# Weights loaded beside phase A, two images ahead instead of four, half a gather for the last tile, image stores earlier in the queue

## The chip, the cores and the metric

The kernel runs on one core of a Trainium2 chip. The metric is the device time of one execution in microseconds (us). A core has TensorE (matmuls, called PE in the profile, its weight loads PEld), VectorE (DVE), ScalarE (ACT), GpSimd (POOL) and SyncE (SP), which here only issues DMAs. Every engine runs its own instructions strictly in order; semaphores order them against each other.

## The reference, cut to what matters

64 images of 3x224x224 are cut into 196 patches of 768 values each. In outline:

```python
h = patches @ W_lin.T + b_lin                    # with a class token: 197 tokens of D = 192
h = h + attention(layernorm(h))                  # linear attention: (q k^T) v / sqrt(D), no softmax
x = layernorm(h)
y = shared_mlp(x)
for i in range(16):                              # experts
    f = (x * pe[i]) @ gate_w + gate_b            # 192 features for each token
    weight, idx = top_k(f, 96)                   # sorted
    weight = softmax(weight)
    y = y + expert_mlp_i(take(x, idx) * weight)
out = h + mlp(layernorm(y))
```

That is 64 x 197 = 12,608 rows. In each row, for each of 16 experts, the upper half of 192 features is sorted out and gathered. The sort takes most of VectorE's time, the gather (as one-hot matmuls) most of TensorE's, ScalarE's and GpSimd's.

## The kernel before

**Phase A** (`phase_a`, lines 127 to 434) embeds the first `LEAD = PER_STEP = 4` images and computes their attention and second layernorm, stage by stage over all four, and stores h, x and x split in three bf16 parts to scratch tensors in DRAM (lines 234 to 236). Its own weights come first on SyncE (L203 to L208), then zeros for the padding rows (L220 to L223), then the patches (L214). GpSimd splits x (L251 to L266).

**The block of constants** (lines 633 to 696) then loads 18 weight tensors (L637, some 7.4 MB), five small inputs (L638 to L641) and a bias row sixteen times (L643), and computes the experts' gate weights (`gatew`, L673). It starts when phase A's engines have all finished, and TensorE waits in it for all of these loads.

**The loop** runs over k = 0 to 100. There are 99 tiles of 128 rows, and iteration k sorts tile k (`sorts`, on VectorE), gathers tile k-1 (`gathers`, k from 1 to 99) and finishes tile k-2 (`finishes`, k from 2 to 100). Iterations 0 to 2, 59, 60, 99 and 100 are written out; 3 to 58 and 61 to 98 are two hardware loops of two iterations each. The iteration that sorts tile k is called tile k here.

Within an iteration the order on TensorE, ScalarE and GpSimd is written out by hand in rounds r = 0 to 50. `UNITS = 48` rounds make one gather: 3 parts of the features by 16 groups of 8 tokens. A round broadcasts the indices of a group (`pair`, L859 and L860), ScalarE turns them into one-hot marks (L1117), TensorE picks candidates (L871, from `xbd`), ScalarE copies them (L1123), GpSimd keeps the right ones (L1321), and TensorE adds them to `acc` three rounds later (`accumulate`, L884). After each part ScalarE evicts `acc` (L1129, rounds 19, 35 and 48) and GpSimd multiplies by the softmax weights (L1311). Between these stand the 18 blocks of the MLPs (16 experts and 2 halves of the shared one: `hidden` L913 or L920, silu L1220 and L1221, product L1316, `down` L932), the gate products for the next tile (L848), the final layernorm and MLP (L940 to L959), and, while images are left, one image.

**One image in each of the first 60 iterations** (`with_image`, `INSIDE = 60`): the embedding at round 0 (`embed`, L968 and L969; ScalarE copies it out of PSUM to `h_i`, `keep_rows`, L1146), then layernorm, q, k, v, memory, attention at round 24, and the second layernorm; GpSimd splits the rows at rounds 32 to 35 (L1349 to L1355). Before `keep_rows` overwrites `h_i` for the next image, ScalarE waits until the six stores of the image before have landed (`s_io`). On ScalarE, `keep_rows` stands between the marks of round 0 and those of round 1.

**SyncE's queue** has one fixed order in iteration k: x of the next tile (L790), the third part's index terms (L780 and L781), x and h for the tiles in work (L796, L800), the first part's terms, the output store (L806), the patches of the next image (L757), the second part's terms (`place_terms(k, 1)`, which waits for ScalarE's cast of round 42, L1109 and L1111), then `load_diagonal` twice (L751, 2 x 24 small DMAs into `xbd`; the second half waits for the last candidates of the gather), and last `store_image` (L766 to L768), which waits for GpSimd's split.

VectorE waits in an iteration for the exponentials' sums (L1416), for an image's deviations (L1474) and for the deviation of the finished tile (L1420, computed by ScalarE at round 24). ScalarE waits for VectorE's sort before it converts the third part's indices (`float_index`, L1102, after `nmax`, L1409), just ahead of round 0.

Of the kernel before, what the change touches and what calls it, by code (L numbers as in the profile page):

```python
# [15 lines left out]

# [13 lines left out]
D = 192  # L30
# [31 lines left out]
PER_STEP = 4  # L62
# [23 lines left out]
EVICT_ROUNDS = [19, 35, UNITS]  # L86
NORMALISE_ROUNDS = [11, 13, 15, 17]
# [39 lines left out]
def phase_a(nc, t, h1_dram, x2_dram, parts_dram):  # L127

    with ExitStack() as ctx:
# [70 lines left out]
        with nc.Block() as block:  # L200
            @block.sync
            def _(sp):
# [23 lines left out]
                load(0)  # L226

# [211 lines left out]
def phase_b(nc, t, h1_dram, x2_dram, parts_dram, out):  # L439

    with ExitStack() as ctx:
# [7 lines left out]
        gatew = sb("gatew", [HALF + 1, 2, E * D])  # L449
        w_gu = sb("w_gu", [K, E, 2 * D])  # L450
        w_dn = sb("w_dn", [HALF, E, 2, D])
        ws_gu = sb("ws_gu", [HALF, 2, 2 * SI])
        ws_dn = sb("ws_dn", [HALF, SHARED, 2, D])
        m1 = sb("m1", [HALF, 2, D])
        m2 = sb("m2", [HALF, 2, D])
        m2b = sb("m2b", [1, D])
        cols = sb("cols", [HALF, 6])
        ident = sb("ident_b", [128, 128])
        pick = sb("pick", [128, GROUPS // 2, 128], BF16)
        gather = sb("gather", [128, 2 * 128 - GROUP])  # L460
        slot_bias = sb("slot_bias", [128, 1])
# [35 lines left out]
        wlin = sb("wlin_b", [128, PC, D])  # L497
        row_kind = sb("row_kind", [2, 2, CHUNK[0]])
        row_base = sb("row_base", [2, D])
        wq = sb("wq_b", [HALF, 2, D])  # L500
        bq = sb("bq_b", [HALF, 2])
        wkv = sb("wkv_b", [HALF + 1, 2, 2 * D])
# [17 lines left out]
        def bank(name, n=1):  # L520
# [8 lines left out]
        s_w = sem("b_weights")  # L529
# [66 lines left out]
        loads = [  # L596
            (w_gu[:], t["w_gu"]), (w_dn[:], t["w_dn"]), (ws_gu[:], t["ws_gu"]), (ws_dn[:], t["ws_dn"]),
            (m1[:], t["m1"]), (m2[:], t["m2"]), (m2b[:], t["m2b"]), (cols[:], t["cols"]), (ident[:], t["ident"]),
            (pick[:], t["pick"]), (gather[:], t["gather"]), (slot_bias[:], t["slot_bias"]),
            (wlin[:], t["w_lin"].rearrange("(c p) n -> p c n", p=128)), (row_kind[:], t["row_kind"]),  # L600
            (row_base[:], t["row_base"]), (wq[:], t["wq"].rearrange("(c p) n -> p c n", p=HALF)),
            (bq[:], t["bq"]), (wkv[:], t["wkv"].rearrange("c p n -> p c n")),
        ]
        N_W = 16 * len(loads)

# [20 lines left out]
        with ExitStack():  # L626
# [18 lines left out]

# [91 lines left out]
        with nc.Block() as block:  # L737
            @block.sync
            def _(sp):
# [43 lines left out]
                def body(k, parity):  # L783
# [29 lines left out]
                    if with_image(k):  # L813
                        store_image(k)
                load_patches(0)
                steps(sp, body)
                sp.wait_ge(s_out, 16 * TILES)

            @block.tensor
            def _(pe):  # L820
# [32 lines left out]
                def broadcast(k, u):  # L853

                    c, half, grp = u // GROUPS, u % GROUPS // 8, u % 8
                    if u % GROUPS == 0:
# [6 lines left out]
                def candidates(k, u, parity):  # L863

                    done = UNITS * (k - 1)
                    if u in (0, GROUPS // 2):
# [3 lines left out]
                    for m in range(SPLIT):  # L870
                        mm = nc.tensor.matmul(p_cand[:, u % 2, :],  # L871
                                              xbd[:, m, u % GROUPS].rearrange("p a b -> p (a b)"),
# [3 lines left out]
                def accumulate(k, u):  # L876

                    grp = u % GROUPS
                    if grp == 0:

                        wait(pe, s_ev, PARTS * (k - 1) + u // GROUPS)
# [3 lines left out]
                                     start=grp == 0, stop=grp == GROUPS - 1).then_inc(s_acc, 1)  # L885
# [193 lines left out]
            def _(act):  # L1079
# [45 lines left out]
                def evict(k, c):  # L1125

                    act.wait_ge(s_acc, UNITS * (k - 1) + GROUPS * (c + 1))
# [67 lines left out]
                def body(k, parity):  # L1195
                    p = 1 - parity
                    if gathers(k):
                        float_index(k - 1, PARTS - 1)
                    for r in range(UNITS + 1):
                        if gathers(k):  # L1200
                            if r < UNITS:
# [3 lines left out]
                            if r:  # L1205
                                copy_candidates(k, r - 1)
                            if r in EVICT_ROUNDS:
                                evict(k, EVICT_ROUNDS.index(r))
# [71 lines left out]
            def _(pool):  # L1280
                def body(k, parity):
# [101 lines left out]
                    for u in range(UNITS + 1):  # L1383
# [8 lines left out]
                        if gathers(k):  # L1392
                            if u:
                                keep(u - 1)
                            if u in NORMALISE_ROUNDS:
                                normalise(NORMALISE_ROUNDS.index(u))
                            if u in EVICT_ROUNDS:
                                weigh(EVICT_ROUNDS.index(u))
# [82 lines left out]
def build(nc, t, out):  # L1481
# [3 lines left out]
    phase_a(nc, t, h1_dram, x2_dram, parts_dram)  # L1485
    phase_b(nc, t, h1_dram, x2_dram, parts_dram, out)
# [70 lines left out]
```

## Time and profile before

| what | us |
|---|---|
| median of 3 executions (17914.12 to 17920.44) | 17914.78 |
| the profiled execution, its own time | 17910.74 |
| its span, first to last instruction | 17908.9 |
| phase A | 0 to 108.7 |
| constants | 108.7 to 168.5 |
| first gates and tile 0 | 168.5 to 356.4 |
| tiles 1 and 2 | 356.4 to 698.8 |
| tiles 3 to 60 | 698.8 to 11184.7 |
| tiles 61 to 98 | 11184.7 to 17730.1 |
| iterations 99 and 100 | 17730.1 to 17908.9 |

The stretches begin where VectorE computes `nmax` of the tile that it has just sorted (L1409), which is its first instruction in an iteration. Busy shares over the span: VectorE 95%, TensorE 86%, ScalarE 67%, GpSimd 53%. The DMA engines are busy for some 8%. A load of `patches_b` is 591.0 KB and lands after 3.8 us in the median; an image's six stores are 517 KB together; each DMA into `xbd` is 3.0 KB.

A row of the timeline gives start, duration, engine, line, operation, output<-inputs, shape and count, and in brackets the engine's idle time before it with what released it; SPq is SyncE issuing DMAs. A row by windows gives the stretch, its length, the busy time (with instructions) of PE, PEld, DVE, ACT and POOL, the granted TensorE clock as a share of full speed, the DMA share and GB/s.

### The profile page before, as it was taken

How to read it: one execution, taken by the hardware profiler on the slowest of the kernel's cores; microseconds unless marked ns; L12 is line 12 of the kernel's file. 1: busy time of each engine (PE TensorE's matmuls, PEld its weight loads, DVE VectorE, ACT ScalarE, POOL GpSimd, SP SyncE). 2: the span in 40 equal slices, each digit the busy share in tenths (PEclk: the TensorE clock that was granted, in tenths of full speed). 3: DMA queues.
4: the chain of work that ended last, by engine and by line, in shares of the span. 5: the costliest groups of instructions: out<-in, count | busy, mean ns of one | idle time of the engine just before them, and what ended most of it. 6: DMA issues, size and time to landing. Idle time of an engine off the chain costs nothing.

```text
span 17908.9 us, 331871 instructions
## 1 busy us (share of the span) xinstructions
PE 15319.5 (86%) x67520; PEld 9060.1 (51%) x67520; DVE 16973.5 (95%) x92624; ACT 11956.7 (67%) x21916; POOL 9435.0 (53%) x9194
## 2 busy tenths in 40 slices
PE   4888888888888888888888888888888888888888
PEld 2555555555555555555555555445444454444445
DVE  6999999999999999999999999999999999999996
ACT  2666676666666666666666666666666666666666
POOL 1555555555555555555555555555555555555555
PEclk6999999999999999999999999999999999999999
DMA  1000000000000010101000000000000000000000
GB/s 41 21 18 20 19 20 19 20 20 19 21 19 21 17 22 17 22 17 22 17 21 18 20 19 17 14 14 12 14 14 14 15 12 14 14 14 14 12 14 11
DMA packets 750830, 317.62 MB, mean 18 GB/s; under 512 B 583923, under 2 KB 663635, under 8 KB 748179
## 3 DMA queue, kind: packets, MB, share of 16 engines
q1 hardware_dynamic: 748371, 291.80, 7.9%
q8 instruction: 693, 11.35, 0.3%
q14 instruction: 1766, 14.47, 0.3%
HBM read 91.59 MB, written 44.14 MB: 8 GB/s over the span
## 4 chain that ended last, share of the span: by engine, by line
DVE 39%; PE 35%; ACT 9%; issue 7%; SPq 5%; POOL 3%; DMA 1%; ACTq 0%; POOLq 0%; DVEq 0%; another core or an unknown queue 0%
DVE idx L1434 14%; DVE g L1445 13%; DVE w L1431 11%; PE acc L884 10%; PE p_cand L871 7%; SPq L751 4%; PE p_h L920 4%; PE p_misc L848 3%; PE p_y L932 3%; PE pair L859 3%; PE pair L860 2%; ACT w L1213 2%; ACT marks L1117 2%; ACT cand L1123 1%; POOL squares L1291 1%
## 5 line engine op out<-in xcount | busy, mean ns | idle before, releaser
L1321 POOL TENSOR_TENSOR cand<-marks,cand 128x512 f32<-128x512 bf16 x4752 | 5511.4, 1162 | 6254.9 <-ACT cand L1123 6249.0
L1434 DVE FIND_INDEX8 idx<-w,g 128x8 uint16<-128x192 f32 x19008 | 6458.1, 352 | 0.0
L1117 ACT ACTIVATE marks<-pair,slot_bias 128x1024 bf16<-128x1024 f32 x4752 | 5278.7, 1111 | 1269.9 <-PE pair L860 1254.3
L1445 DVE MATCH_REPLACE8 g<-w,g 128x192 f32<-128x192 f32 x17424 | 5839.8, 343 | 0.0
L1431 DVE MAX8 w<-g 128x8 f32<-128x192 f32 x19008 | 5791.7, 346 | 0.0
L884 PE MATMUL acc<-cand,gather 128*128 128x512 f32 x9504 | 4942.1, 604 | 591.5 <-ACT gat L1129 305.8
L871 PE MATMUL p_cand<-marks,xbd 128*128 128x512 bf16 x14256 | 4005.6, 391 | 0.0
L1123 ACT ACTIVATE cand<-p_cand 128x512 f32<-128x512 f32 x4752 | 2817.7, 593 | 17.3 <-PE p_cand L871 17.3
L884 PEld LDWEIGHTS acc<-cand,gather 128*128 128x128 f32 x9504 | 1800.0, 193 | 1459.5 <-POOL cand L1321 439.0
L859 PE MATMUL pair<-terms,pick 128*128 128x512 bf16 x4752 | 1887.4, 397 | 607.4 <-ACT marks L1117 497.9
L871 PEld LDWEIGHTS p_cand<-marks,xbd 128*128 128x128 bf16 x14256 | 1427.1, 100 | 1802.2 <-issue 231.7
L920 PEld LDWEIGHTS p_h<-gwt,w_gu 96*96 96x96 f32 x12672 | 1556.3, 163 | 799.7 <-issue 796.4
L848 PE MATMUL p_misc<-gatew,xt 96*128 96x384 f32 (+1 forms) x3196 | 1326.2, 541 | 716.1 <-ACT gwt L1137 658.1
L860 PE MATMUL pair<-terms,pick 128*128 128x512 bf16 x4752 | 1872.9, 394 | 72.5 <-issue 72.5
L920 PE MATMUL p_h<-gwt,w_gu 96*96 96x128 f32 x12672 | 1645.8, 272 | 1.3 <-ACT act L1221 0.7
L932 PEld LDWEIGHTS p_y<-w_dn,act 96*128 96x128 f32 x6336 | 1132.0, 192 | 770.6 <-issue 744.7
L1316 POOL TENSOR_TENSOR act<-act 96x256 f32<-96x256 f32 x1782 | 1289.8, 724 | 367.7 <-ACT act L1221 367.1
L1220 ACT ACTIVATE act<-p_h 96x256 f32<-96x256 f32 x1782 | 677.6, 380 | 1174.0 <-PE p_h L920 1011.7
L1434 DVE MATCH_VALUE_LOAD idx<-w,g 128x8 f32 x19008 | 1385.3, 73 | 0.0
L1445 DVE MATCH_VALUE_LOAD g<-w,g 128x8 f32 x17424 | 1340.0, 77 | 0.0
L932 PE MATMUL p_y<-w_dn,act 96*128 96x192 f32 x6336 | 1303.2, 327 | 0.9 <-POOL act L1316 0.9
L848 PEld LDWEIGHTS p_misc<-gatew,xt 96*128 96x128 f32 (+1 forms) x3196 | 637.7, 209 | 1049.7 <-ACT gwt L1137 679.0
(154 smaller groups left out, 12537.5 us busy)
## 6 DMA issues: line engine op xcount, KB each, us to landing
terms<-digits SPq DMA_DIRECT2D x594, 128.0 KB, 2.3
terms<-squares SPq DMA_DIRECT2D x594, 128.0 KB, 2.3
xbd<-parts_scratch SPq DMA_DIRECT2D x4752, 3.0 KB
patches_b<-in_patches SPq DMA_DIRECT2D x60, 591.0 KB, 3.8
xin<-x_scratch SPq DMA_DIRECT2D x100, 96.0 KB, 2.0
xsh<-x_scratch SPq DMA_DIRECT2D x99, 96.0 KB, 2.1
h1t<-h_scratch SPq DMA_DIRECT2D x99, 96.0 KB, 2.0
out_rows<-res SPq DMA_DIRECT2D x99, 96.0 KB, 1.7
```

Source lines behind the costliest of these rows:

```text
L848: mm = nc.tensor.matmul(p_misc[:, 0:2 * D], xt[0:HALF + f, f, :], gatew[0:HALF + f, f, 2 * q * D:2 * (q + 1) * D], start=f == 0, stop=f == 1)
L859: nc.tensor.matmul(pair[:, 0, :], pick[:, grp, :], terms[c][:, half, 0, :], start=True, stop=True)
L871: mm = nc.tensor.matmul(p_cand[:, u % 2, :], xbd[:, m, u % GROUPS].rearrange("p a b -> p (a b)"), marks[u % RING][:, 0, :], start=m == 0, ...
L884: nc.tensor.matmul(acc[:, :], gather[:, first:first + 128], cand[u % DEEP][:], start=grp == 0, stop=grp == GROUPS - 1).then_inc(s_acc, 1)
L920: mm = nc.tensor.matmul(p_h[0:HALF, m * 128:(m + 1) * 128], w_gu[:, e, m * HALF:(m + 1) * HALF], gwt[(e // BATCH) % 2][:, e % BATCH, :], s ...
L932: mm = nc.tensor.matmul(p_y[:, 0:D], act_s[b % 2][:, 0, f * 128:(f + 1) * 128], wd, start=b == 0 and f == 0, stop=b == BLOCKS - 1 and f == 1)
L1117: nc.scalar.activation(marks[u % RING][:], pair[:], ACT.Relu, bias=slot_bias[:], scale=-1.0).then_inc(s_hot, 1)
L1123: nc.scalar.activation(cand[u % DEEP][:], p_cand[:, u % 2, :], ACT.Copy).then_inc(s_cs, 1)
L1321: nc.gpsimd.tensor_tensor(cand[u % DEEP][:], marks[u % RING][:, 1, :], cand[u % DEEP][:], ALU.mult).then_inc(s_kept, 1)
L1431: nc.vector.max(tops[i], feats[i]).then_inc(s_sort, 1)
L1434: op = nc.vector.max_index(idx[:, 2 * pair + i, 8 * r:8 * r + 8], tops[i], feats[i])
L1445: nc.vector.match_replace(feats[i], tops[i], feats[i], LOWEST).then_inc(s_sort, 1)
```

## The change

1. The weights of the loop are allocated ahead of phase A (`allocate_weights`), and their 18 loads are issued in phase A, behind the load of its patches. The block of constants no longer issues them; it still waits for them.
2. `PER_STEP` and with it `LEAD` go from 4 to 2, so `INSIDE` goes from 60 to 62: two images more pass through the loop, and its first hardware loop runs over iterations 3 to 60.
3. In iteration 99, which gathers the last tile (64 rows, half a tile), the gather has 24 rounds instead of 48; evictions stand at rounds 11, 19 and 24, normalisations at rounds 5 to 8. The MLP blocks keep their rounds.
4. `store_image(k)` moves in SyncE's queue from the end of the iteration to just behind the load of the next patches, ahead of `place_terms(k, 1)` and both `load_diagonal`.

```diff
-PER_STEP = 4
+PER_STEP = 2
...
-EVICT_ROUNDS = [19, 35, UNITS]
-NORMALISE_ROUNDS = [11, 13, 15, 17]
+def groups_of(k):
+    return GROUPS // 2 if isinstance(k, int) and k == TILES else GROUPS
+def evict_rounds(k):
+    n = groups_of(k)
+    return [n + LAG, 2 * n + LAG, PARTS * n]
+def normalise_rounds(k):
+    first, step = (11, 2) if groups_of(k) == GROUPS else (5, 1)
+    return [first + step * j for j in range(E // BATCH)]
...
                 load(0)
+                for dst, src in held.loads:
+                    sp.dma_start(dst, src).then_inc(held.loaded, 16)
...
-                    for dst, src in loads:
-                        sp.dma_start(dst, src).then_inc(s_w, 16)
                     sp.dma_start(pos_w, t["pos_w"]).then_inc(s_pe, 16)
...
                     if with_image(k) and not (isinstance(k, int) and k == INSIDE - 1):
                         load_patches(k + 1)
+                    if with_image(k):
+                        store_image(k)
                     if sorts(k):
                         place_terms(k, 1)
                         load_diagonal(k, 0)
                         load_diagonal(k, 1)
-                    if with_image(k):
-                        store_image(k)
                 load_patches(0)
                 steps(sp, body)
                 sp.wait_ge(s_out, 16 * TILES)
+                sp.wait_ge(s_bd[1], 16 * SPLIT * GROUP * TILES)
...
                 def body(k, parity):
+                    n = PARTS * groups_of(k)
                     for r in range(UNITS + LAG):
                         if gathers(k):
-                            if r < UNITS:
+                            if r < n:
                                 broadcast(k, r)
-                            if 1 <= r < UNITS + 1:
+                            if 1 <= r < n + 1:
                                 candidates(k, r - 1, parity)
-                            if r >= LAG:
+                            if LAG <= r < n + LAG:
                                 accumulate(k, r - LAG)
```

ScalarE's and GpSimd's rounds are bounded in the same way.

## Rows read from the trace of the kernel before

**Rows 1.** The page, part 4: shares of the chain that ended last

```profile
DVE 39%; PE 35%; ACT 9%; issue 7%; SPq 5%; POOL 3%; DMA 1%; ACTq 0%; POOLq 0%; DVEq 0%; another core or an unknown queue 0%
```

**Rows 2.** View by windows: all later image tiles; tiles 33; 34; 61 and 62

```profile
698.80:11184.70 10485.90, 9173.40 (x40883) 5485.41 (x40881) 9934.93 (x54229) 7233.87 (x13429) 5669.99 (x5671) 0.95 0.09 19
6125.80:6305.00 179.20, 156.47 (x699) 93.51 (x698) 171.25 (x936) 124.89 (x232) 96.44 (x97) 0.95 0.09 20
6305.00:6487.00 182.00, 159.13 (x715) 95.38 (x714) 171.34 (x935) 124.97 (x233) 99.25 (x100) 0.96 0.09 19
11184.70:11528.90 344.20, 292.53 (x1276) 169.81 (x1276) 341.65 (x1866) 228.15 (x408) 181.58 (x168) 0.93 0.07 14
```

**Rows 3.** View of waits over the image tiles: total us, times, longest

```profile
ACT h_i L1146 <- DMA parts_scratch<-parts_b: 544.4, 55, 11.7
DVE rstd_b L1420 <- ACT sd_b L1252: 239.1, 57, 4.4
DVE rtotal L1416 <- ACT w L1213: 145.5, 56, 4.1
```

**Rows 4.** Timeline, ScalarE, start of tiles 0, 33, 34 (start, us, engine, what)

```profile
206.53 0.33 ACT L1146 ACTIVATE h_i<-p_misc 99x192 f32<-99x192 f32 x1 [6.86 <-PE p_misc L969]
...
6141.49 0.33 ACT L1146 ACTIVATE h_i<-p_misc 99x192 f32<-99x192 f32 x1 [7.52 <-DMA parts_scratch<-parts_b]
...
6321.14 0.33 ACT L1146 ACTIVATE h_i<-p_misc 99x192 f32<-99x192 f32 x1 [11.15 <-DMA parts_scratch<-parts_b]
```

**Rows 5.** Timeline, TensorE, end of the embedding in tiles 0, 33, 34

```profile
205.93 0.56 PE L969 MATMUL p_misc<-row_base,row_kind 2*98 2x192 f32 x2
...
6138.47 0.56 PE L969 MATMUL p_misc<-row_base,row_kind 2*98 2x192 f32 x2
...
6313.25 0.56 PE L969 MATMUL p_misc<-row_base,row_kind 2*98 2x192 f32 x2
```

**Rows 6.** Timeline, SyncE's queue, end of tile 33

```profile
6288.95 0.48 SPq L780 DMA_DIRECT2D terms<-digits  x1
...
6300.10 16.08 SPq L751 DMA_DIRECT2D xbd<-parts_scratch  x31
...
6318.91 0.33 SPq L768 DMA_DIRECT2D parts_scratch<-parts_b  x1
```

**Rows 7.** Timeline, GpSimd, last split of tile 33's image

```profile
6265.91 1.05 POOL L1355 TENSOR_TENSOR parts_b<-qt_rest,parts_b 99x192 bf16<-99x192 f32 x2
```

**Rows 8.** Timeline of phase A, and a window of it

```profile
35.00 0.62 DVE L381 TENSOR_TENSOR h<-pa,base 99x192 f32<-99x192 f32 x2 [3.20 <-PE pa L285]
...
42.80 0.62 DVE L381 TENSOR_TENSOR h<-pa,base 99x192 f32<-99x192 f32 x2 [3.28 <-PE pa L285]
...
85.77 1.21 POOL L251 TENSOR_TENSOR parts<-x,zeros 99x192 bf16<-99x192 f32 x2 [84.79 <-DVE x L370]
...
49.50:76.00 26.50, 26.47 (x119) 20.73 (x120) 6.17 (x14) 6.87 (x16) 0.00 (x0) 0.88 0.00 1
```

**Rows 9.** A window of the weights' transfer, then the timeline around it

```profile
120.00:130.00 10.00, 0.00 (x0) 0.00 (x0) 0.00 (x0) 0.00 (x0) 0.00 (x0) 0.50 1.06 236
...
108.74 0.33 SPq L637 DMA_DIRECT2D w_gu<-in_w_gu  x1
...
146.38 4.78 SPq L643 DMA_DIRECT2D gatew<-in_gate_b  x16
...
156.44 1.44 PE L690 MATMUL p_misc<-cand 96*16 96x192 f32 x4 [76.10 <-DMA gatew<-in_gate_b]
```

**Rows 10.** Timeline, TensorE, the last two iterations

```profile
17802.08 1.91 PE L913 MATMUL p_h<-xst,ws_gu 96*96 96x128 f32 x16
...
17876.25 0.61 PE L902 MATMUL p_misc<-ident_b,w 128*96 128x128 f32 x4 [1.53 <-POOL w L1311]
...
17879.81 1.11 PE L920 MATMUL p_h<-gwt,w_gu 96*96 96x128 f32 x8 [0.74 <-ACT act L1221]
...
17881.66 1.11 PE L920 MATMUL p_h<-gwt,w_gu 96*96 96x128 f32 x8
```

More of the change, by code:

```diff
@@ L15 @@
 from contextlib import ExitStack
+from dataclasses import dataclass
 import concourse.bass as bass
@@ L124, in wait, with allocate_weights, sb, phase_a @@
     engine.wait_ge(semaphore, value)
-def phase_a(nc, t, h1_dram, x2_dram, parts_dram):
+@dataclass
+class Weights:
+    gatew: object
+    w_gu: object
+    w_dn: object
+    ws_gu: object
+    ws_dn: object
+    m1: object
+    m2: object
+    m2b: object
+    cols: object
+    ident: object
+    pick: object
+    gather: object
+    slot_bias: object
+    wlin: object
+    row_kind: object
+    row_base: object
+    wq: object
+    bq: object
+    wkv: object
+    loaded: object
+    loads: list
+def allocate_weights(nc, ctx, t):
+    def sb(name, shape, dt=F32):
+        return ctx.enter_context(nc.sbuf_tensor(name, shape, dt))
+    gatew = sb("gatew", [HALF + 1, 2, E * D])
+    w_gu = sb("w_gu", [K, E, 2 * D])
+    w_dn = sb("w_dn", [HALF, E, 2, D])
+    ws_gu = sb("ws_gu", [HALF, 2, 2 * SI])
+    ws_dn = sb("ws_dn", [HALF, SHARED, 2, D])
+    m1 = sb("m1", [HALF, 2, D])
+    m2 = sb("m2", [HALF, 2, D])
+    m2b = sb("m2b", [1, D])
+    cols = sb("cols", [HALF, 6])
+    ident = sb("ident_b", [128, 128])
+    pick = sb("pick", [128, GROUPS // 2, 128], BF16)
+    gather = sb("gather", [128, 2 * 128 - GROUP])
+    slot_bias = sb("slot_bias", [128, 1])
+    wlin = sb("wlin_b", [128, PC, D])
+    row_kind = sb("row_kind", [2, 2, CHUNK[0]])
+    row_base = sb("row_base", [2, D])
+    wq = sb("wq_b", [HALF, 2, D])
+    bq = sb("bq_b", [HALF, 2])
+    wkv = sb("wkv_b", [HALF + 1, 2, 2 * D])
+    loads = [
+        (w_gu[:], t["w_gu"]), (w_dn[:], t["w_dn"]), (ws_gu[:], t["ws_gu"]), (ws_dn[:], t["ws_dn"]),
+        (m1[:], t["m1"]), (m2[:], t["m2"]), (m2b[:], t["m2b"]), (cols[:], t["cols"]), (ident[:], t["ident"]),
+        (pick[:], t["pick"]), (gather[:], t["gather"]), (slot_bias[:], t["slot_bias"]),
+        (wlin[:], t["w_lin"].rearrange("(c p) n -> p c n", p=128)), (row_kind[:], t["row_kind"]),
+        (row_base[:], t["row_base"]), (wq[:], t["wq"].rearrange("(c p) n -> p c n", p=HALF)),
+        (bq[:], t["bq"]), (wkv[:], t["wkv"].rearrange("c p n -> p c n")),
+    ]
+    loaded = ctx.enter_context(nc.semaphore("b_weights"))
+    return Weights(gatew, w_gu, w_dn, ws_gu, ws_dn, m1, m2, m2b, cols, ident, pick, gather, slot_bias, wlin, row_kind, row_base, wq, bq, wkv, loaded, loads)
+def phase_a(nc, t, h1_dram, x2_dram, parts_dram, held):
     with ExitStack() as ctx:
@@ L446, in sem @@
             return ctx.enter_context(nc.semaphore(name))
[L449 to L461, printed above, removed]
+        gatew = held.gatew
+        w_gu = held.w_gu
+        w_dn = held.w_dn
+        ws_gu = held.ws_gu
+        ws_dn = held.ws_dn
+        m1 = held.m1
+        m2 = held.m2
+        m2b = held.m2b
+        cols = held.cols
+        ident = held.ident
+        pick = held.pick
+        gather = held.gather
+        slot_bias = held.slot_bias
+        wlin = held.wlin
+        row_kind = held.row_kind
+        row_base = held.row_base
+        wq = held.wq
+        bq = held.bq
+        wkv = held.wkv
+        s_w, N_W = held.loaded, 16 * len(held.loads)
         ones = sb("ones", [1, 128])
@@ L1484, in build @@
     parts_dram = nc.dram_tensor("parts_scratch", [SPLIT, PADDED, D], BF16, kind="Internal").ap()
[L1485 to L1486 removed]
+    with ExitStack() as ctx:
+        held = allocate_weights(nc, ctx, t)
+        phase_a(nc, t, h1_dram, x2_dram, parts_dram, held)
+        phase_b(nc, t, h1_dram, x2_dram, parts_dram, out, held)
 def kernel(**inputs):
```

55 lines of the change are left out of this document (21 added, 34 removed).

## The prediction

> **What bounds the kernel now.** I read the chain of waits first. VectorE holds 39% of it and TensorE 35% [rows 1], so no single engine bounds the span, and the stretches have to be separated. The view by windows does this [rows 2]. Tiles 61 and 62, without an image, take 344.2 us together, of which VectorE is busy 341.65: there the sort is the bound, at 172.1 us a tile. Tiles 33 and 34, with an image, take 179.2 and 182.0, and VectorE is busy 171.3 in each. Over all of tiles 3 to 60 (58 of them) it is idle for 10485.9 - 9934.9 = 551 us, 9.5 us a tile. So an image costs 180.6 - 172.1 = 8.5 us, and what sets the end of an image tile is the gather chain of TensorE and ScalarE, not the sort.
>
> The view of waits says what VectorE lacks: it waits for ScalarE's deviation of round 24 (239.1 us) and for the exponentials (145.5) [rows 3]. So ScalarE is late from early in the tile. Its own largest wait for a transfer is that of `h_i` for the last image's stores, 544.4 us in 55 waits, 9.9 us each [rows 3]. SyncE's queue explains it: at the end of tile 33 the second part's terms are issued at 6288.95, then the 48 loads of `xbd` until 6316.18, then the six stores, the last at 6318.91, and ScalarE starts `h_i` at 6321.14 [rows 4, 6].
>
> **The stores moved up (tiles 3 to 61).** The stores' input is ready long before: GpSimd ends the split at 6266.96, 22 us ahead of the terms' issue [rows 6, 7]. Moved up, the stores go out in that gap. Their issue takes some 2.8 us (about 0.45 for each; 6316.18 to 6319.24 for six now [rows 6]), and what SyncE is moved past, the terms and the `xbd` loads, waits for ScalarE's cast anyway. The six stores that used to stand ahead of the next x load also leave the end of the iteration, so nothing there becomes later. I price the move on the other DMAs at nothing; if the gap of 22 us were gone, it would cost the 2.8 us of issue plus the lateness of the split.
>
> Not the whole wait of 9.9 us goes, because `h_i` also needs the embedding. In tile 0, where no store is in the way, `h_i` starts 206.53 - 205.93 = 0.60 us after the start of the last embedding matmul [rows 4, 5]. In tile 33 it could so start at 6138.47 + 0.60 = 6139.07 instead of 6141.49, 2.4 us earlier; in tile 34 at 6313.85 instead of 6321.14, 7.3 us earlier [rows 4, 5]. The odd tiles follow a loop's back edge, where TensorE comes late with the embedding, and that hides most of the stall; the even ones don't. The pair gives 9.7 us, 4.85 a tile, and I chose these two tiles because they are near the mean of the others.
>
> Does VectorE let all of it through? The gain is below the 9.5 us a tile that VectorE idles, and below the (239.1 + 145.5) / 57 = 6.7 us for which it waits on the two lines named [rows 3]. After the change a tile takes 180.6 - 4.85 = 175.8 us, still 3.7 above the sort's 172.1. What is late next is then the same chain without its stall: the embedding's 5 us of matmuls between the marks of rounds 0 and 1, and the back edges. Tiles 4 to 59 (56 of them) give 56 x 4.85 = 272 us; in tile 3, which still starts with VectorE as its bound, I count 3 us less, and the last transition is alike. Bounds: 0, if something else on SyncE takes the place of the stall, and 56 x 6.7 = 375.
>
> **Two images more in the loop.** Each turns a tile of 172.1 into one of 175.8: +3.7 us, +7.4 for both. With the stall still there it would be +17. The loop as a whole: 272 - 3 - 7 = 262 us less.
>
> **Two images fewer in phase A.** Each stage runs over the images one after the other, so the work of two goes and the latencies stay. Embedding: the second image's sum starts at 35.00 and the fourth's at 42.80 [rows 8], -7.8. From 49.5 to 76.0 TensorE is busy for 26.47 of 26.5 us with four images' transposes, q, k, v and memory [rows 8]: half, -13.2. The rest up to GpSimd's start at 85.77 (the 6 us from the sums to 49.5 and 9.8 after 76.0) holds per-image work of two layernorms and the attention product; I take -5 of 16 (bounds 0 and -8). GpSimd splits an image in four operations of about 1.2 us each (the first is 1.21 [rows 8]), two images: -9.2. Sum -35 us, bounds -28 and -38.
>
> **The weights beside phase A.** SyncE issues the 18 loads from about 22 us on, behind the patches; nothing on its queue is due before the stores of phase A at some 64 us. They carry 7.4 MB; at 236 GB/s, what their transfer reached with nothing beside it [rows 9], that is 31 us after the patches (1.2 MB, 5 us), so they have landed at about 59 us. In the block of constants TensorE now starts 156.44 - 108.74 = 47.7 us after the first load is issued [rows 9]. Left are the small inputs (four at 0.5) and the sixteen bias rows, 4.8 us of issue, then 156.44 - 151.16 = 5.3 us until the last has landed [rows 9]: 12.5. So -35 us, bounds -28 and -38.
>
> The Trainium skill (DMA: Bandwidth & Descriptors, section "Queues, rings and completion order") says that each DMA engine consumes the descriptors of a ring in order. By this rule the patches, issued first, aren't slowed by the weights, but phase A's stores would queue behind whatever of them hasn't landed. The window in rows 9 leaves 5 us of margin; at half its rate the stores would come 26 us late and this part would give 9 us instead of 35.
>
> **Half a gather in iteration 99.** Rounds 0 to 22 stay, with one eviction more among them (+1). The first shared block starts at 17802.08; the next iteration's first transposes are at 17876.25, 74.2 us later [rows 10]. In between 24 rounds of gather go, while the ten MLP blocks, the final layernorm and the MLP of the tile before stay. In iteration 100 blocks without a gather follow each other in 17881.66 - 17879.81 = 1.85 us [rows 10]. Ten blocks: 18.5; the two shared ones have 16 matmuls for 8, 1.91 us against 1.11, +1.6; table loads, the last eviction, the serial layernorm and MLP and two transpose batches I estimate at 15. Together 35 + 1, so -38 us. Bounds: -30, if the MLP's steps don't overlap with the blocks, and -45.
>
> **Sum.** 262 + 35 + 35 + 38 = 370 us. The profiled execution took 17910.74 us, 1.8 more than its span; 17910.7 - 370 = 17541. It lies 4 us below the median of 17914.78, so the median after should be 17545 us, -2.1%. About 0.2%, 36 us, is what a measurement of this kernel can tell from no change.
>
> **Rivals.**
> - *VectorE becomes the bound of the image tiles.* If the earlier `h_i` also sheds time at the back edges, all 62 image tiles go down to 172.1: 3.7 x 60 = 222 us more, 17323. For it: VectorE is idle 9.5 us a tile. Against it: the embedding and the 2.4 of tile 33 show that at odd tiles most of the wait belongs to TensorE. 4%.
> - *Half of the stall comes back.* Something else in SyncE's order (the next x load, the patches) is late in its place: loop 131 less, 17676. Against it: the x load moves ahead by the stores' 3 us. 9%.
> - *The wait goes but the chain is as long as before*, because another operand of round 0 or 1 is late as well: the loop gives 0 and the two images cost 17: 17914.8 - 108 + 17 = 17824. Against it: TensorE's transposes of round 1 wait for nothing but `h_i`. 6%.
> - *Phase A's stores wait for the weights*, at half the rate of the window in rows 9: +26, 17571. It lies inside the forecast's range and is counted with it, at 8 of its 78 in 100.
> - *The stores block the index terms: slower than before.* SyncE now waits for GpSimd's split ahead of `place_terms(k, 1)`; behind it stand the terms and the 48 loads that the next tile's first candidates need. If the split came after the cast, each us would be a us of every image tile. To eat 370 + 36 us it takes 7 us in each of 59 tiles, from a split that is more than 22 - 3 + 7 = 26 us later than now [rows 6, 7]. 17960 or more. 3%.
>
> **Numbers.** The forecast has 78%. Range 17480 to 17680: low, the parts at their better bounds plus half way to the first rival; high, the second rival. Faster by over 0.2%: 0.96 (all but the last rival and a small rest), within 0.2%: 0.01, slower 0.03.
>
> **What would show it.** In the profile after: no wait of `h_i` for a store, but one for the embedding (L969's counterpart), 4 to 6 us; image tiles of some 176 us in pairs of 351 to 353; VectorE still idle some 4 us in each; phase A ending near 74 us and the first matmul of the constants near 86; the last `nmax` to the end 140 instead of 178.8 us. Wrong if image tiles stay above 178 us, if the terms' issue moves later against the cast, or if phase A's stores wait for the weights.

## The result and the profile after

The changed kernel takes 17402.03 us (median of 4 runs, 17401.48 to 17404.01) against 17914.45 for the kernel before on the same chip: a ratio of 0.9714, 95% interval 0.9697 to 0.973. It is 512 us faster; the forecast was 370 (17545), and 17402 lies below the range of 17480 to 17680. The direction came as forecast, and so did the end of ScalarE's wait for the stores; the size of the loop's gain did not. Executions at a far lower granted clock (one of e8, one of e10, two of the kernel before beside e9 to e12) are left out of every figure here.

First the page of the kernel after, part 4, shares of the chain that ended last; it answers to [rows 1]:

```profile
PE 41%; DVE 39%; ACT 9%; issue 6%; POOL 4%; ACTq 0%; POOLq 0%; DVEq 0%; DMA 0%; another core or an unknown queue 0%
```

SyncE's queue (SPq), 5% of the chain before, is no part of it any more. The view by windows of the kernel after, with the columns of [rows 2] and the same stretches in the same order: tiles 3 to 60, tile 33, tile 34, tiles 61 and 62 (which now carry an image).

```profile
625.24:10715.26 10090.02, 9057.86 (x40937) 5440.24 (x40935) 9927.50 (x54231) 7231.58 (x13456) 5674.75 (x5683) 0.97 0.09 20
5843.19:6016.87 173.68, 155.25 (x699) 93.20 (x698) 171.15 (x936) 124.68 (x232) 96.50 (x97) 0.96 0.09 20
6016.87:6191.12 174.25, 157.31 (x715) 94.50 (x714) 171.19 (x936) 124.71 (x233) 99.24 (x100) 0.97 0.09 20
10715.26:11058.30 343.04, 301.82 (x1359) 178.35 (x1357) 341.97 (x1869) 239.01 (x438) 191.25 (x185) 0.97 0.08 15
```

Tiles 3 to 60 lost 10485.9 - 10090.0 = 395.9 us while VectorE's busy time stayed (9934.93 and 9927.50): its idle time fell from 551 to 162.5 us, from 9.5 to 2.8 a tile. Tile 33 lost 5.5 us and tile 34 7.75; forecast were 2.4 and 7.3. The odd tile is the surprise.

The waits of the kernel after, ScalarE's `h_i` and VectorE's three largest (total us, times, longest us), over the whole span:

```profile
ACT h_i L1216 <- PE p_misc L1038: 276.7, 60, 9.9
...
DVE rstd_b L1491 <- ACT sd_b L1323: 134.7, 29, 66.4
DVE nmax L1480 <- remote: 114.6, 45, 2.8
DVE rdev_i L1545 <- ACT dev_i L1231: 62.0, 57, 1.6
```

Within tiles 3 to 60 alone, the stretch that compares with [rows 3], the wait for `sd_b` fell from 239.1 to 22.2 us:

```profile
DVE rstd_b L1491 <- ACT sd_b L1323: 22.2, 27, 2.2
```

`h_i` waits for no store any more. It waits for the embedding (L1038, L969 before), 4.6 us each, as forecast. The wait for the exponentials (`rtotal`), 145.5 us in the image tiles of [rows 3], is gone. VectorE's wait of 2.5 us in 45 tiles for `nmax` is not new; what it is comes out in the last experiment.

Where the 508.4 us of the span went (17908.9 - 17400.5), from the starts of VectorE's `nmax`:

| stretch | before | after | gain | forecast |
|---|---|---|---|---|
| start to the first `nmax` (both edits of phase A) | 356.4 | 283.2 | 73.2 | 70 |
| tiles 1 and 2 | 342.4 | 342.0 | 0.3 | 0 |
| tile 3 to the last `nmax` | 17031.3 | 16634.7 | 396.6 | 262 |
| last `nmax` to the end | 178.8 | 140.6 | 38.2 | 38 |

Only one line is off, by 134.6 us. To see it, I compare TensorE's timeline at the start of tile 33, where the hardware loop has just branched back. First the kernel before (`pair` is L859 and L860, the embedding L968 and L969):

```profile
6128.89 0.39 PE L859 MATMUL pair<-terms,pick 128*128 128x512 bf16 x1 [2.27 <-issue]
6132.16 0.59 PE L860 MATMUL pair<-terms,pick 128*128 128x512 bf16 x1 [2.88 <-issue]
6132.53 3.39 PE L968 MATMUL p_misc<-wlin_b,patches_b 128*99 128x192 f32 x12
...
6138.47 0.56 PE L969 MATMUL p_misc<-row_base,row_kind 2*98 2x192 f32 x2
```

Then the kernel after (`pair` is L927 and L928, the embedding L1037 and L1038):

```profile
5846.36 0.48 PE L927 MATMUL pair<-terms,pick 128*128 128x512 bf16 x1 [2.15 <-issue]
5846.63 0.63 PE L928 MATMUL pair<-terms,pick 128*128 128x512 bf16 x1
5847.06 3.54 PE L1037 MATMUL p_misc<-wlin_b,patches_b 128*99 128x192 f32 x12
...
5853.14 0.56 PE L1038 MATMUL p_misc<-row_base,row_kind 2*98 2x192 f32 x2
```

"issue" is idle time for which the profile shows nothing waited for. Before, TensorE paused twice behind the back edge: 2.27 us ahead of its first instruction of the tile and 2.88 us between two broadcasts that follow each other directly and have no wait between them. After, the second pause is absent. The page, part 5, has the second broadcast of both kernels; its last column is the idle time before it:

```profile
L860 PE MATMUL pair<-terms,pick 128*128 128x512 bf16 x4752 | 1872.9, 394 | 72.5 <-issue 72.5
...
L928 PE MATMUL pair<-terms,pick 128*128 128x512 bf16 x4728 | 1844.5, 390 | 0.0
```

The 72.5 us are 27 pauses, one at each back edge of the image loop, 2.7 us in the mean; after, there is none. The diff touches neither the two broadcasts nor anything that they wait for.

So there are two theories for the missing gain. **A, position:** the pause is the fetch of instructions, and it hits between the broadcasts only because of where the loop stands in TensorE's program; phase A's two images stood ahead of it. **B, traffic:** something that SyncE moved at that time held TensorE up, and it went with the stores.

### The profile page after: what moved, and what is told of

It reads as the page before. It is cut to its first block, busy times and chain, and to the rows that moved or that the text cites. A ratio compares the mean times of both kernels' runs of the same rounds, so it can differ in the third digit from the quotient of the medians.

```text
span 17400.5 us, 331481 instructions
## 1 busy us (share of the span) xinstructions
PE 15135.9 (87%) x67368; PEld 8978.9 (52%) x67368; DVE 16954.1 (97%) x92582; ACT 11916.2 (68%) x21908; POOL 9411.8 (54%) x9182
## 4 chain that ended last, share of the span: by engine, by line
PE 41%; DVE 39%; ACT 9%; issue 6%; POOL 4%; ACTq 0%; POOLq 0%; DVEq 0%; DMA 0%; another core or an unknown queue 0%
DVE idx L1505 14%; DVE g L1516 13%; PE acc L953 11%; DVE w L1502 11%; PE p_cand L940 7%; PE p_h L989 4%; PE p_y L1001 4%; PE p_misc L915 3%; PE pair L927 3%; PE pair L928 3%; ACT marks L1187 2%; ACT w L1284 2%; PE p_misc L1037 2%; POOL squares L1362 1%; POOL squares L1365 1%
## 5 line engine op out<-in xcount | busy, mean ns | idle before, releaser
L940 PE MATMUL p_cand<-marks,xbd 128*128 128x512 bf16 x14184 | 3950.1, 388 | 0.0
L927 PE MATMUL pair<-terms,pick 128*128 128x512 bf16 x4728 | 1859.9, 393 | 630.5 <-ACT marks L1187 522.0
L928 PE MATMUL pair<-terms,pick 128*128 128x512 bf16 x4728 | 1844.5, 390 | 0.0
```

Source lines behind the costliest of these rows:

```text
L927: nc.tensor.matmul(pair[:, 0, :], pick[:, grp, :], terms[c][:, half, 0, :], start=True, stop=True)
L940: mm = nc.tensor.matmul(p_cand[:, u % 2, :], xbd[:, m, u % n].rearrange("p a b -> p (a b)"), marks[u % RING][:, 0, :], start=m == 0, stop= ...
```

## The experiments

Each run's own kernel before took a median of 17903 to 17914 us; intervals are those of the ratio to it. "Pair" is the mean of an odd and an even image tile over tiles 5 to 56, from the starts of `nmax`: 362.19 in the kernel before, 348.13 in the one after.

**The stores alone (e1), and the stores with eight instructions more (e2).** The edit of e1 is point 4 of the change alone. e2 adds, in TensorE's program just ahead of the loop's first transposes,

```diff
+                for _ in range(4):
+                    nc.tensor.matmul(p_y[0:16, 0:16], pick[:, 0, 0:16], pick[:, 0, 0:16], start=True, stop=True)
```

that is, four bf16 matmuls and their weight loads. All later runs named "pad" have this edit with another count.

> The kernel before with the image stores moved up and nothing else. TensorE's program is the same as before, instruction for instruction. Theory A (the second stall of TensorE at the image loop's back edge, between its two broadcast matmuls, 2.9 us in each of 27, hangs on where the loop's first instructions lie in TensorE's program): the stall stays, an even and an odd tile take 351 us together, about 17645 us. Theory B (the stall comes from what SyncE's queue transfers at that time, and went with the stores): it goes here too, a pair takes 348 us, 17560.

Measured: 17604.33 us, 0.9832 (0.9815 to 0.9848), pair 351.51; tile 3 to the last `nmax` 16721.5, 309.8 less than before.

> The stores moved up, and ahead of TensorE's loop code four tiny matmuls more (8 instructions with their weight loads, 0.3 us once), whose output nothing reads. A: the loop's start moves by 8 places and the second stall goes or moves to where matmuls in the queue hide it: about 80 us less than with the stores alone. B: the same time as with the stores alone, within 5 us.

Measured: 17512.66 us, 0.9781 (0.9764 to 0.9797), pair 348.06, 16629.9. Eight instructions that do nothing for the result and run once are worth 92 us. In e1 the stores have moved and the pause is still there (the record of L859 is missing in both traces, so the first bracket holds both pauses); in e2 it is gone. TensorE's timeline of e1 at the same place, then of e2:

```profile
5971.00 0.59 PE L860 MATMUL pair<-terms,pick 128*128 128x512 bf16 x1 [4.94 <-issue]
5971.38 4.04 PE L968 MATMUL p_misc<-wlin_b,patches_b 128*99 128x192 f32 x12
...
5918.53 0.38 PE L860 MATMUL pair<-terms,pick 128*128 128x512 bf16 x1 [2.34 <-issue]
5918.74 3.79 PE L968 MATMUL p_misc<-wlin_b,patches_b 128*99 128x192 f32 x12
5922.47 0.56 PE L969 MATMUL p_misc<-row_base,row_kind 2*99 2x192 f32 x2
```

SyncE's order is the same in e1 and e2, so theory B falls, and in its general form theory A stands.

**The changed kernel padded by 26 instructions (e3), and all but the stores (e4).** e4 is the changed kernel with the stores back at the end of the iteration.

> The kernel after, with thirteen tiny matmuls (26 instructions) ahead of TensorE's loop code, whose output nothing reads. In the trace of after a pause stands some 25 to 30 instructions behind the loop's start, hidden by queued matmuls. A: it moves to between the broadcasts or near them and costs 2 to 3 us at each of 28 back edges: 17402 + 55 to 85. B: 17402, within 5 us.

Measured: 17401.22 us, 0.9719 (0.9703 to 0.9735), pair 348.07: nothing changed. My guess of where the bad position lies was wrong.

> The kernel after with the stores back at the end of the iteration. By the steps of the prediction: 73 us less before the loop and 38 less in the tail, and two images more at 8.5 us each with the stall in place: about 17820. In both theories the wait for the stores hides what TensorE gains at the back edge (A), so this run only measures the other parts; if it is far below 17800, the stores' share is smaller than thought.

Measured: 17825.07 us, 0.9955 (0.9938 to 0.9972), pair 362.32. The other three points alone bring 81 us. ScalarE's timeline of e4 in tile 33 shows why the odd tile is no shorter although its second pause is gone too:

```profile
6062.81 1.09 ACT L1187 ACTIVATE marks<-pair,slot_bias 128x1024 bf16<-128x1024 f32 x1
6075.57 0.33 ACT L1216 ACTIVATE h_i<-p_misc 99x192 f32<-99x192 f32 x1 [11.66 <-DMA parts_scratch<-parts_b]
```

The wait for the stores is 11.66 us, against 7.52 in [rows 4]: it takes back what TensorE gained. The pause counts only once the stores are out of the way, so the two gains are worth more together than apart.

**How often the bad position repeats (e5 to e7).** The stores alone, with 32, 64 and 128 bf16 matmuls ahead of the loop, 64, 128 and 256 instructions.

> The kernel before with the stores moved, and 32 tiny matmuls (64 TensorE instructions, their output unused) ahead of the first transposes of the loop's code. Theory A (what decides is where the loop's first instructions stand in TensorE's program, against a repeated boundary): if the boundary repeats every 64 instructions or less in a number that divides 64, the second pause at the image loop's back edge is there again as in the run with the stores alone: pairs of 351.5, time 17605. If it repeats over a longer stretch, the pause stays away as with 8 instructions: pairs of 348.1, time 17513. Rival (any instruction more ahead of the loop takes the pause away, whatever their number): 17513.

> As the run with 64, with 64 tiny matmuls (128 TensorE instructions). Theory A: with a boundary every 128 instructions, or every 64, the pause is back: pairs of 351.5, 17605; with a longer period, 17513. The rival gives 17513.

> As the runs with 64 and 128, with 128 tiny matmuls (256 TensorE instructions). Theory A: a period of 64, 128 or 256 gives pairs of 351.5 and 17605. If all three show 348.1 and 17513, the period is another or there is none, and the rival stands.

Measured: 17514.72 us and pair 348.21; 17510.64 and 348.08; 17605.99 and 351.55 (ratios 0.9779, 0.9777 and 0.983, each within 0.002). At 256 the pause is back where it was. TensorE's timeline of e7:

```profile
5969.64 0.39 PE L859 MATMUL pair<-terms,pick 128*128 128x512 bf16 x1 [2.07 <-issue]
5972.91 0.59 PE L860 MATMUL pair<-terms,pick 128*128 128x512 bf16 x1 [2.88 <-issue]
```

So "any instruction more" falls, and the position is bad again after 256 instructions and not after 64 or 128.

That the pause is a fetch can be read from the page, part 3, which counts the DMA packets that carry instructions. Queue q8 in e1, e2 and e7 (packets, MB, share):

```profile
q8 instruction: 693, 11.35, 0.3%
...
q8 instruction: 666, 10.91, 0.3%
...
q8 instruction: 694, 11.37, 0.3%
```

A packet is 16 KB (11.35 MB in 693). Without the pause some 27 packets fewer are fetched, about one for each of the 28 turns of the image loop: 668 in e5 and 667 in e6, which lack the pause, 693 in the kernel before, which has it. Around the back edge into tile 33 the kernel before fetches three (6124 to 6137 us) and the kernel after two (5841.5 to 5854.5). The 256 instructions of e7 are one packet more than e1. This is what the Trainium skill says of the instruction cache (Advanced Engine Details and Errata, section "ISA Cache"): lines of 16 KB, 256 instructions each. What it says of the cost (Runtime: NRT & Kernel Launch, section "Instruction fetch mechanics": crossing such a boundary is mostly hidden) does not hold just behind this loop's taken branch, where it costs 3.5 us a turn (351.55 in e7 against 348.08 in e6), of which the pause itself is 2.7. Further inside the loop the trace agrees: in tiles 3 to 60 of e7 TensorE has no other pause of 1 us or more marked "issue".

**The same place in the changed kernel (e9, e13, e16, e18), and in between (e14, e15, e17).** If phase A's missing instructions had moved the changed kernel's loop off the bad position, putting them back must restore the pause. e9 has 65 bf16 matmuls ahead of the loop.

> The changed kernel with 65 tiny matmuls (130 TensorE instructions, output unused) ahead of the first transposes of the loop's code. The two images that left phase A took 128 instructions of matmuls and 2 waits out of TensorE's program, 130; this puts the loop back to where it stood in the kernel before. Theory A (position, repeated every 256 instructions): the second pause comes back at all image back edges between the two broadcasts, odd tiles of 177.2 in place of 173.8, pairs of 351.5, 17402 + 90 = 17492. Rival (the pause left with something else of the change, and padding the changed kernel does nothing, as with 26 instructions): 17402.

Measured: 17404.6 us, 0.972 (0.9703 to 0.9738), pair 348.09. It missed: either something else had taken the pause away, or 130 was the wrong number. e13 puts 64 f32 matmuls and four waits back into phase A itself; e14 pads the stores-only kernel with 64 f32 matmuls (`ident` in place of `pick`); e15 with 127 bf16 ones, one less than e7; e16 the changed kernel with one.

> The changed kernel with 64 f32 matmuls of 16 x 16 and two waits behind phase A's last product, output unused: TensorE's program has again as many instructions of each kind in phase A's block as before. Theory A (position): the loop stands where it stood, the second pause is back at every image back edge, pairs of 351.5, 17402 + 90 = 17492. Rival (something else of the change took the pause away): pairs of 348.1 and 17402 to 17406.

> The kernel before with the stores moved and 64 tiny f32 matmuls ahead of the loop's code, where the run with 64 tiny bf16 ones showed no second pause. If an f32 matmul takes as much room in the program as a bf16 one: pairs of 348.1, 17511. If it takes twice as much (or four times): 64 of them are as long as the 128 bf16 ones that brought the pause back, pairs of 351.5, 17606.

> The kernel before with the stores moved and 127 tiny bf16 matmuls, one less than the 128 that brought the pause back. If the bad position is a single place (the boundary has to fall between the two broadcasts): pairs of 348.1, 17511. If it is some instructions wide: pairs of 351, 17600.

> The changed kernel with one tiny bf16 matmul ahead of the loop's code. If an f32 matmul is twice as long in the program, the changed kernel's loop stands 64 x 4 + 2 = 258 instructions earlier than before, 2 short of the bad position, and this puts it there: pairs of 351.5, 17492. If it is not: 17402.

Measured: e13 17406.38 us, 0.9718 (0.9701 to 0.9734), pair 348.10; e14 17598.54, pair 351.54; e15 17606.93, pair 351.58; e16 17404.12, pair 348.12. e14 says that an f32 matmul takes twice the room of a bf16 one: 64 bf16 ones left the loop clear of the pause, 64 f32 ones bring it back, and the page of e14 has 694 instruction packets on q8, one block of 256 more than e1, as e7 has. e15 says that the bad position is more than one place wide, and its timeline shows the pause moving with the code:

```profile
5970.98 0.38 PE L860 MATMUL pair<-terms,pick 128*128 128x512 bf16 x1 [2.38 <-issue]
5974.26 4.15 PE L968 MATMUL p_misc<-wlin_b,patches_b 128*99 128x192 f32 x12 [2.90 <-issue]
```

With one matmul and its weight load less ahead of the loop than in e7, the pause of 2.9 us stands one matmul later, behind L860 in place of ahead of it. e13 and e16 still missed. Eight of the 64 matmuls that left phase A were transposes, and I had put plain matmuls in their place. e17 and e18 put back 56 matmuls, 8 transposes and four waits (fewer than the two images had); e17 is the kernel before with the stores moved and `PER_STEP` at 2, e18 the changed kernel:

```diff
+                for _ in range(2):
+                    pe.wait_ge(s_kv, 2 * n_img)
+                    pe.wait_ge(s_qt, n_img)
+                    for _ in range(28):
+                        nc.tensor.matmul(pa[0][0:16, 0:16], wq[:, 0, 0:16], wq[:, 0, 0:16], start=True, stop=True)
+                    for _ in range(4):
+                        nc.tensor.transpose(pa[0][0:16, 0:16], wq[0:16, 0, 0:16], ident[0:16, 0:16])
```

> The kernel before with the stores moved and two images fewer in phase A, and in phase A's block on TensorE exactly the 56 matmuls, 8 transposes and 2 waits put back that left with the two images. If TensorE's own program alone decides the position: the pause is back, pairs of 351.5, time 17605 - 35 + 7 = 17577. If it stays away (348.1, 17577 - 95 = 17482), the position depends on something outside TensorE's own instructions ahead of the loop, such as the programs of the other engines, which phase A's two images shorten too.

> The changed kernel with the same 56 matmuls, 8 transposes and 2 waits put back in phase A's block. If transposes counting differently was all that the earlier try lacked: pairs of 351.5, 17492. If something else of the change moved the program: pairs of 348.1, 17402 to 17406.

Measured: e17 17577.9 us, 0.9815 (0.9786 to 0.9843), pair 351.41, the 17577 of theory A; e18 17497.66 us, 0.977 (0.9742 to 0.9799), pair 351.49. TensorE's timeline of e18 (the record of the first broadcast, L934, is missing, so both pauses stand in one bracket):

```profile
5897.40 0.59 PE L935 MATMUL pair<-terms,pick 128*128 128x512 bf16 x1 [5.57 <-issue]
5897.78 4.05 PE L1044 MATMUL p_misc<-wlin_b,patches_b 128*99 128x192 f32 x12
```

This settles it: the changed kernel lacks the pause because its TensorE program ahead of the loop is shorter by phase A's two images; to put that length back is enough to bring the pause back, with all else of the change in place. Its page counts 694 packets on q8, against 665 for the kernel after and 666 for e13. Its loop from tile 3 on takes 16727.9 us with the pause and 16634.7 without, 93 us. The misses agree with this if a transpose takes less room than an f32 matmul: e13 then put the loop beyond the old position. How much room a transpose takes was not measured by itself.

**The two edits of phase A, each alone (e10, e11).** e10 issues the weights in phase A and changes nothing else; e11 sets `PER_STEP` to 2 and changes nothing else.

> The kernel before with the weights' loads issued in phase A, behind its patches, and nothing else. The prediction's term: the first nmax 35 us earlier, 17911 - 35 = 17876. Rival: phase A's stores wait for the weights, +26, 17902.

> The kernel before with two images in phase A in place of four, and nothing else. With the image stall still there: phase A -35, two tiles of 181 in place of 172, +17 to +18. Sum -17, 17894. TensorE's second pause is gone here too (its program is 130 instructions shorter), but ScalarE waits for the stores until 9 us into the tile anyway, so the pairs stay at 362.2 to 362.3 (theory A); if the pause counted in full beside the stall, pairs of 359.3 and 17812 (rival).

Measured: e10 17863.9 us, 0.9978 (0.9968 to 0.9988), the first `nmax` 39.3 us earlier. e11 17903.85 us, 1.0 (0.999 to 1.001), the first `nmax` 34.7 us earlier, but the loop 25.2 us longer and pairs of 362.42. By itself, taking two images out of phase A shows no gain: with the stall in the loop, 25.2 of the 34.7 us that the start saves are lost there, and the rest is within the interval of 0.1%. The rival of 17812 falls; the pause does not count beside the stall.

**Fewer back edges (e8, e12).** What is left of the back edge in the changed kernel? e8 makes four iterations a turn of the image loop, and writes the last two out:

```diff
-            with engine.Fori(3, INSIDE - 2, 2) as k:
+            with engine.Fori(3, INSIDE - 6, 4) as k:
                 body(k, 1)
                 body(k + 1, 0)
+                body(k + 2, 1)
+                body(k + 3, 0)
+            body(INSIDE - 3, 1)
+            body(INSIDE - 2, 0)
```

The loop has 14 turns, over iterations 3 to 58, and so the 13 back edges of the expectation.

> The changed kernel with its first hardware loop over four iterations a turn in place of two: 13 turns and one pair written out, 13 back edges in place of 28. In the changed kernel an odd tile (behind a back edge) takes 10.24 + 7.01 us from the last marks of the tile before to the marks of its second round, an even one 7.43 + 5.60: 4.2 us more. Theory A (the surplus is the fetch of instructions at a taken branch, and code that runs on has none): 15 back edges fewer give up to 15 x 4.2 = 63, of which the sort as the bound (172.1 a tile, pairs of 344.2) lets through 15 x 3.9 = 58: 17344 to 17360. Rival (TensorE's program is fetched from memory anyway, and longer code pauses elsewhere as often): 17402.

Measured: 17335.56 us, 0.9678 (0.9659 to 0.9698), 66 us faster than the changed kernel, 4.4 us for each of 15 back edges and a little more than expected. e12 makes it eight iterations for the first loop and six for the second.

> The changed kernel with eight iterations a turn in the first hardware loop (7 turns in place of 29) and six in the second (6 in place of 18). The run with four a turn gave pairs without a back edge of 344.0 us against 348.2 with one: 6 back edges fewer than there give 25. In the second loop a tile behind a back edge takes 173.5 and the other 171.1: 12 fewer give 12 x 2.4 = 29, if the surplus is VectorE's own pause. 17337 - 25 - 29 = 17283. If the second loop's 2.4 us aren't of the back edge but of the two tiles' different work: 17312. If longer code pauses elsewhere: 17337 or more.

Measured: 17277.99 us, 0.9649 (0.9632 to 0.9666). It beats both kernels: 124 us faster than the changed one, 3.5% faster than the one before. Against e8, tiles 3 to 60 lost 39 us and tiles 61 to 98 lost 25 (10029.4 to 9990.3 and 6543.8 to 6519.2). Expected were 25 and 29: that the sum came out so near (17278 for 17283) is in part luck. The view by windows of e12, tiles 35, 36, 41 and 42 (image tiles; the loop branches back ahead of 35 and behind 42), then tiles 67 and 68 (no image; the second loop branches back behind 68):

```profile
6136.82:6309.34 172.52, 153.15 (x699) 91.87 (x698) 171.06 (x936) 124.68 (x232) 96.48 (x97) 0.97 0.09 21
6309.34:6481.31 171.97, 154.90 (x707) 93.11 (x706) 171.19 (x936) 124.67 (x233) 97.88 (x99) 0.98 0.09 20
...
7169.35:7341.32 171.97, 154.97 (x707) 93.07 (x706) 171.20 (x936) 124.67 (x233) 97.88 (x99) 0.98 0.09 20
7341.32:7515.61 174.29, 158.10 (x715) 94.86 (x714) 171.18 (x936) 124.73 (x233) 99.28 (x100) 0.97 0.09 20
...
11643.03:11814.14 171.11, 145.52 (x638) 84.57 (x638) 170.84 (x934) 113.93 (x204) 90.77 (x84) 0.93 0.07 14
11814.14:11987.52 173.38, 146.33 (x638) 84.80 (x638) 170.83 (x934) 113.83 (x204) 90.77 (x84) 0.93 0.07 14
```

Away from a back edge an image tile takes 171.97 us with VectorE busy 171.19: there the sort is the bound, image or not. VectorE's waits in e12 (total us, times, longest):

```profile
DVE nmax L1482 <- remote: 27.7, 11, 2.8
```

Against 114.6 in 45 tiles of the changed kernel: so the 2.5 us ahead of `nmax` are VectorE's own pause at the back edge. It is also what tiles 61 and 62 of [rows 2] take beyond VectorE's busy time, 344.20 - 341.65 = 2.55 us. The profile names its releaser "remote".

## Why the prediction was wrong in its size, and where it held

- **What bounds the kernel, and the mechanism of the stores: right.** The wait for the stores is gone from the waits and SPq from the chain; no wait took its place but the forecast one for the embedding. The first rival, VectorE as the bound, did not come true in the changed kernel (2.8 us idle a tile, where some 4 were forecast, and pairs of 348.1, where 351 to 353 were) but nearly; it needed e12.
- **The term that failed: 4.85 us a tile for the moved stores.** Alone they gave 309.8 us against 269 forecast. The pair after was right: 351.5 forecast (361.2 - 9.7), 351.51 measured. The pair before was not: I took tiles 33 and 34, 361.2 us together in [rows 2], as the mean, while pairs average 362.19. Over the 26 pairs of tiles 5 to 56 that is 277.8 us measured for 252 forecast, 26 of the 41 us. The other 15 lie in the image tiles at either end, 3, 4 and 57 to 59, which gave 31.7 us for 16 forecast. Tiles 58 and 59 alone gave 15.3: they have no back edge beside them and came down to 172.0 and 172.1 us, the sort's bound, which the forecast's mean of 4.85 a tile left out. The 3 us taken off for tile 3 were wrong as well; it gained 3.3.
- **The step that was not in the sum: the back edge.** The prediction wrote that odd tiles "follow a loop's back edge, where TensorE comes late with the embedding", and took this lateness as given: tile 33 could start `h_i` at 6139.07 and no earlier. 2.88 us of it were a second pause that depends on the length of the program ahead, and the change shortens it. It measures 93 us, by e18 against the kernel after; with the 41 of the step above it covers the 134.6. That the change also took the pause away was luck: no part of it was meant to.
- **Two images more in the loop: right** at +7; between e1 and e17 the loop grew by 5.3. With the stall the forecast was 17, and e11 measured 25.2. The two new image tiles, 60 and 61, account for 17.8 of that, and pairs 0.23 us longer for 6.
- **Phase A with two images: right.** Forecast 35, 34.7 in e11. GpSimd's split starts at 61.73 in place of 85.77 [rows 8].
- **The weights beside phase A: the forecast was somewhat low.** Forecast 35, bound 38; 39.3 in e10, just outside. The rival that phase A's stores wait for the weights fell. By the Trainium skill's rule of the rings (DMA: Bandwidth & Descriptors, section "Queues, rings and completion order") they could only have waited if weights had not landed. Here the trace does not put this to the test, for the weights had landed: the traffic falls from 301 to 59 GB/s between 55 and 60 us, near the 59 us forecast, and the first store goes out at 66.44, directly behind the split. Phase A ends at 75.5 us, near the 74 forecast. Two windows of the kernel after (the last two figures are the DMA share and GB/s), then the timeline:

```profile
50.00:55.00 5.00, 5.00 (x24) 3.58 (x23) 1.67 (x3) 0.49 (x1) 0.00 (x0) 1.00 1.08 301
55.00:60.00 5.00, 3.09 (x19) 2.76 (x17) 2.50 (x11) 0.51 (x2) 0.00 (x0) 1.00 0.21 59
...
65.36 1.05 POOL L344 TENSOR_TENSOR parts<-rest,parts 99x192 bf16<-99x192 f32 x2
...
66.44 0.31 SPq L312 DMA_DIRECT2D h_scratch<-h  x1
```

- **Half a gather in iteration 99: right.** 38.2 us for 38. The estimate of ten blocks and 15 us for the serial rest held: from the first shared block to the transposes of the next iteration it now takes 17367.90 - 17333.81 = 34.1 us, where 35 were forecast and 74.2 stood before.
- **The range.** By its own recipe, the better bounds of the parts (3, 3 and 7 us) and half of the first rival's 222, the low end comes to 17421 and not to the 17480 that was written; 17402 lies below both. A bound on the loop's gain by what VectorE idles there, 551 us or 9.5 a tile, would have held the result; I used 6.7 from two named waits, 375 in all, and left out that VectorE's other idle time in these tiles was open.

## What to carry to other kernels

Idle time marked "issue" between two instructions that need nothing is a cost with a cause of its own: add it up over the turns of the loop before taking a stretch as fixed, and say in the forecast that anything which changes the program's length ahead of a loop can add or remove it. The count of instruction packets on the page tells two such kernels apart (693 and 666 here). When a change is timed, time a kernel padded by a few idle instructions as well, or 0.5% of luck is credited to the edit. More iterations a turn of a hardware loop save back edges: 4.4 us for each of 15 here (66 us), and 124 us with the second loop. And an average tile should be taken as an average of all pairs, not from one that looks typical.

## What the runs showed of the hardware

- At the back edge of a hardware loop TensorE pauses ahead of the first instruction: 106.6 us at the 45 back edges of the kernel before, 2.4 each; 2.07 to 2.44 us in tile 33 of the traces that have both broadcasts (before, after, e7, e10).
- At some positions of the loop in TensorE's program a second pause follows within the first few instructions, 2.7 us in the mean (72.5 us at 27 back edges of the kernel before; 2.37 to 2.88 in tile 33 of e10 and of the kernel before), and a pair of tiles takes 3.4 to 3.5 us more. With 8, 64 or 128 instructions more ahead of the loop none is seen (e2, e5, e6), with 254 or 256 it is back (e15, e7), and about one 16 KB packet of instructions more is fetched a turn.
- An f32 matmul takes the room of two bf16 ones in TensorE's program (e14, by time and by its 694 packets). The gap between e13 and e18 shows that a transpose takes another room than an f32 matmul; that it is less is argued from the misses, not measured.
- VectorE has a pause of 2.4 to 2.8 us at each back edge too (27.7 us in 11 for e12, 114.6 in 45 for the kernel after), and ScalarE shows 2.57 us of "issue" there in tile 33 of the changed kernel.
- Loops of three to four times as many iterations a turn cost nothing elsewhere that could be seen: between back edges, the image tiles of e12 exceed VectorE's busy time by 0.8 us.
